# Eight products on zeros left out of the last twenty microseconds of a two-block transformer kernel

## The edit

The definition of `warm_tail` and its eight calls are taken out. The six calls of `warm_start` stay, and so does everything else.

```diff
             def warm_start(c):
                 warm(psG)
 
-            def warm_tail(i):
-                pe.wait_ge(s_silu, STEP0[-1])
-                warm(psG)
-
...
             d_ff(1, 1)
-            warm_tail(0)
             c_xT(3)
             d_q(0, 1)
             d_q(1, 1)
             c_scores(3)
-            warm_tail(1)
             d_v2(1)
-            warm_tail(2)
-            warm_tail(3)
             d_xnT(2)
             d_ff(0, 2)
-            warm_tail(4)
-            warm_tail(5)
             c_pT(3)
             d_ff(1, 2)
             c_av(3)
             d_q(0, 2)
             d_q(1, 2)
-            warm_tail(6)
             d_v2(2)
             d_xnT(3)
             d_ff(0, 3)
             d_ff(1, 3)
             d_q(0, 3)
             d_q(1, 3)
-            warm_tail(7)
             d_v2(3)
```

## The program it belongs to

```python
x = x + jnp.tanh(g_xattn[0]) * _L0_xattn_ref(_layernorm(x, axis=-1), ctx_1024, ...)   # attention over heads, per token
x = x + jnp.tanh(g_ffn[0]) * _L0_ffn_ref(_layernorm(x, axis=-1), ...)                 # 16 experts, 4 chosen per token
x = x + jnp.tanh(g_xattn[1]) * _L1_xattn_ref(_layernorm(x, axis=-1), ctx_1024, ...)   # softmax over 64 context rows
x = x + jnp.tanh(g_ffn[1]) * _L1_ffn_ref(_layernorm(x, axis=-1), ...)

def _L1_ffn_ref(x, U1, V1, b1, U2, V2, b2):
    P = jnp.einsum('bsd,dr->bsr', x, U1)
    H = jax.nn.gelu(jnp.einsum('bsr,rf->bsf', P, V1) + b1)
    Q = jnp.einsum('bsf,fr->bsr', H, U2)
    return jnp.einsum('bsr,rd->bsd', Q, V2) + b2
```

## The kernel as it stood

| what | before |
|---|---|
| median of 3 runs | 114.74 us (114.7 to 115.66) |
| profiled execution, its own time | 114.59 us |
| its span | 112.7 us |
| mean granted TensorE clock | 0.997 |
| TensorE busy (products, weight loads) | 100.8 us, 77.4 us |
| VectorE, ScalarE, GpSimd busy | 81.0, 66.4, 49.9 us |
| all products on zeros (14 calls, 28 passes) | 10.1 us busy, 494 ns mean |
| their share of the chain that ended last | 7% |

### Profiler output for the unedited kernel

One profiled execution on the slowest core, in us unless ns is written; L12 is line 12 of the kernel. 1 busy time (PEld: TensorE's weight loads), 2 busy tenths in 40 slices (PEclk: granted clock), 3 DMA queues, 4 the chain that ended last, 5 costly groups with the idle time before them and its releaser, 6 DMA issues.

```text
span 112.7 us, 1961 instructions
## 1 busy us (share of the span) xinstructions
PE 100.8 (89%) x570; PEld 77.4 (69%) x570; DVE 81.0 (72%) x280; ACT 66.4 (59%) x147; POOL 49.9 (44%) x70
## 2 busy tenths in 40 slices
PE   7997876969989998999989999999999999896880
PEld 6886322344767896768858989988969996673630
DVE  0009795998999999999999999789688754306001
ACT  0337554058754765258495259674879959974450
POOL 6007289763977916979435705170013007202200
PEclk9999999999999999999999999999999999999998
DMA  2969990000000000000000000000000100100101
GB/s 54 399 203 387 314 332 13 0 0 0 3 6 0 3 0 0 0 0 6 3 3 0 0 0 0 6 0 0 0 3 6 47 0 3 47 0 0 47 6 47
DMA packets 5435, 5.45 MB, mean 48 GB/s; under 512 B 912, under 2 KB 4368, under 8 KB 5424
## 3 DMA queue, kind: packets, MB, share of 16 engines
q1 hardware_dynamic: 4848, 4.53, 12.7%
q10 hardware_dynamic: 576, 0.80, 2.0%
HBM read 4.80 MB, written 0.52 MB: 47 GB/s over the span
## 4 chain that ended last, share of the span: by engine, by line
PE 47%; POOL 24%; issue 11%; DVE 9%; ACT 6%; POOLq 0%; DVEq 0%; ACTq 0%
PE psY L1347 9%; PE psG L1170 7%; POOL prod L254 6%; POOL prod L245 6%; PE psU L1309 6%; PE psL L1397 6%; PE psG L1296 6%; POOL folded L329 3%; POOL folded L317 2%; PE psL L1404 2%; ACT ff L1052 2%; PE psC L1330 2%; POOL rstdB L300 2%; POOL w_down L354 2%; DVE psQ L455 2%
## 5 line engine op out<-in xcount | busy, mean ns | idle before, releaser
L1347 PE MATMUL psY<-w_down,hid 128*128 128x128 f32 x128 | 16.9, 276 | 0.5 <-DVE hid L635 0.5
L1309 PE MATMUL psU<-xnTB,w_up 128*128 128x256 f32 x64 | 16.8, 386 | 0.2
L1296 PE MATMUL psG<-xnTB,w_gate 128*128 128x256 f32 x64 | 16.9, 386 | 0.1
L1347 PEld LDWEIGHTS psY<-w_down,hid 128*128 128x128 f32 x128 | 15.6, 192 | 1.0 <-issue 0.8
L1030 ACT ACTIVATE gated<-psG 128x512 f32<-128x512 f32 x16 | 9.6, 598 | 10.9 <-PE psG L1296 10.8
L300 POOL TENSOR_TENSOR rstdD<-mvD,neg_half 128x2 f32<-128x2 f32 x4 | 2.8, 702 | 25.0 <-DVE mvD L433 25.0
L254 POOL TENSOR_TENSOR prod<-attn,kv 128x1024 f32<-128x1024 f32 x4 | 9.4, 2358 | 9.8 <-DVE attn L484 9.8
L1309 PEld LDWEIGHTS psU<-xnTB,w_up 128*128 128x128 f32 x64 | 11.2, 190 | 2.9 <-issue 1.8
L245 POOL TENSOR_TENSOR prod<-q,kv 128x1024 f32<-128x1024 f32 x4 | 9.4, 2346 | 7.2 <-ACT q L972 7.2
L1296 PEld LDWEIGHTS psG<-xnTB,w_gate 128*128 128x128 f32 x64 | 11.2, 190 | 2.0 <-issue 1.0
L627 DVE TENSOR_TENSOR glu<-gated,psU 128x512 f32<-128x512 f32 x16 | 10.7, 666 | 1.0 <-PE psU L1309 1.0
(11 more groups left out here) (162 smaller groups left out, 216.9 us busy)
## 6 DMA issues: line engine op xcount, KB each, us to landing
X<-in_x SPq DMA_DIRECT2D x4, 128.0 KB, 6.5
w_gate<-in_experts_in SPq DMA_DIRECT2D x1, 512.0 KB, 7.8
w_up<-in_experts_in SPq DMA_DIRECT2D x1, 512.0 KB, 8.6
w_down<-in_experts_out SPq DMA_DIRECT2D x1, 512.0 KB, 8.9
ctxM<-in_ctx_m SPq DMA_DIRECT2D x1, 512.0 KB, 5.6
out<-X SPq DMA_DIRECT2D x4, 128.0 KB, 1.8
w_kv<-in_ctx_kv ACTq DMA_DIRECT2D x1, 384.0 KB, 4.7
w_head<-in_head SPq DMA_DIRECT2D x1, 384.0 KB, 5.5
```

The costliest lines, as they stand in the source:

```text
L1296: ins = T.matmul(psG[:, q * W[c]:(q + 1) * W[c]], w_gate[:, pair * P:(pair + 1) * P], xnT["B"][:, 0:W[c]], start=True, stop=True)
L1309: ins = T.matmul(psU[:, q * W[c]:(q + 1) * W[c]], w_up[:, pair * P:(pair + 1) * P], xnT["B"][:, 0:W[c]], start=True, stop=True)
L1347: ins = T.matmul(psY[:, t * D:(t + 1) * D], hid[:, k % 2, q * W[c] + t * P:q * W[c] + (t + 1) * P], w_down[:, PER_STEP[c] * k + q, :], sta ...
```

## A guess before measuring

The prediction took the kernel, where the change acts, to be bound by a ladder between TensorE and ScalarE. Its terms: 114.74 - 0.2 (zeros gone) + 1.5 (clock fall) = 116.0 us, range 114.4 to 117.1.

## Timing with the edit

New time over old: 1.0141, so slower.

Without the eight products the kernel took 116.37 us (median of 4 executions, 116.21 to 116.53), against 114.72 us for the kernel before in the same comparison (114.57 to 115.66): 1.4% slower, ratio 1.0141 with a 95% interval of 1.0092 to 1.0189. That lies within the predicted range and 0.37 us above the predicted time.

A forecast was written before the change was run, and what follows sets the result against it.

The forecast's parts named there:

- The gain from the zeros themselves: Eight products on zeros, four on the chain that ended last (2.13 us): removing them wins about 0.2 us, clock unchanged.
- the one on the closing product: Closing product behind the second place of zeros: weights loaded at 103.09, start allowed at 103.21, at most 0.1 us won.
- The 0.14 us at the second half of the feed-forward product: Behind the first zeros on the chain: its bank is freed at 99.77, so its start at 99.91 moves 0.14 us at most.
- A fall of the clock as slightly the likelier case: Without zeros, TensorE's clock falls to 1.2 GHz between 99 and 105 us; chance of slower by over 1%: 0.51.
- One round of the ladder pays: If the clock falls, four feed-forward passes cost +0.9 us and two smaller products about +0.3 each: +1.5 us.
- Two such rounds: If the clock falls and both rounds of the ladder, third and last pair of tiles, pay: up to 2.5 us.
- the strongest way to the other side: Remaining products keep TensorE's clock at 1.00 through the gaps, giving 114.5 us; chance of a time within 1%: 0.45.

## Looking back

### Why the prediction was right

**The main cause.** The kernel became 1.4% slower because TensorE's clock fell to 1.2 GHz in the last part. TensorE waits there for other engines in two gaps, of which the products on zeros ("the zeros") filled a part: the first ahead of the feed-forward products of the third pair of tiles (about 95 to 98 us), the second around the closing product of that pair (about 102.5 to 105 us). In the profiled execution without the zeros the granted clock was 0.50 from about 97.6 to 104.4 us, where the kernel before has 1.00; the tail, from the start of the last product ahead of the gaps to the start of the last product of the kernel, took 19.37 us instead of 17.34. In eight traces of this kernel with different sets of the zeros kept, the four in which the clock held show 17.34 us each, and the four in which it fell 18.93 to 19.37 us. With the zeros cut from 256 columns to 16, all instructions and waits in place, three executions of four took 116.25 to 116.58 us, and the one in which the trace shows the clock held took 114.06.

**The gain from the zeros themselves, 0.2 us: the reason was right, the size nothing.** The zeros held 2.13 us of the chain that ended last. I said that nearly all of it comes back at once, since the products behind them wait for something else anyway, and allowed 0.2 us as a gain. The gain is nothing: the tail is 17.34 us with the zeros, with only three of them, and with all of them cut to 16 columns, as long as the clock holds. The step that failed is the one on the closing product. I took the 0.1 us between 103.09, when its weights were loaded, and 103.21, when the chain lets it begin, for time to be won. But the timeline has it begin at 103.10, right behind the copy of qT that it reads, which ended at 103.04 (102.67 + 0.37); 103.21 is only the modelled end of the zeros. With two zeros kept, neither of them in front of it, and the clock at 1.00 there, the closing product began 1.15 us after `d_q` (102.43 to 103.58); with the zeros in front it was 1.16 (101.94 to 103.10). The 0.14 us at the second half of the feed-forward product was not there either. That product waits for the GELU, which itself started at 98.93 behind the load of its function table (97.63 + 1.28 = 98.91) and not behind the zeros, and 0.14 us pass between the end of the GELU and the product without any zeros too (100.12 and 100.26).

**A fall of the clock as slightly the likelier case: right, and too timid.** I gave it about one half. All four executions without the zeros took 116.21 to 116.53 us, with mean clocks of 0.963 to 0.985. I expected the fall between 99 and 105 us; in the trace it came at 97.6, directly behind the first gap. I read the right sign from the rows: the granted clock of 0.50 after the engine's last product, and only some 2.1 busy of 4.8 us left without the zeros. The Trainium skill says of this ("TensorE: Matmul & The Clock Gate", section "What's actually happening") that the default state is throttled and activity releases the throttle. The traces agree where the engine had rested: in the kernel before the clock was at 0.50 by 112.1 us, after a last product that ended at about 110.0, and each of the first ten passes of the kernel took 0.46 us against 0.22 later. 0.50 and 1.00 are the only two levels in any record of this case; the record reads 1.00 from 0 us on and so doesn't show that slow start. The section "HAM oscillation — how this bites in real kernels" of that page of the Trainium skill tells of a clock lost to long waits for a DMA. Here it was lost without one: the longest pause of the engine's products between 92 us and the fall was 0.97 us, which VectorE ended, and in the two microseconds ahead of the fall the engine was busy for 0.68 us, against 1.60 in the same stretch before.

**One round of the ladder pays, 1.5 us: the right mechanism, the size too low.** The ladder is the alternation of TensorE and ScalarE: product, GELU, product, copy, product. I priced four feed-forward passes at +0.9 us and two smaller products, `d_q` and the closing one, at +0.3 us each. Both halves of the feed-forward product, of four passes each, lie on the ladder, since the GELU of the first frees the bank for the second; I priced one. The first half went from 1.13 to 1.89 us, of which 0.67 reached the chain, as the table load in ScalarE had hidden the rest; the second from 1.10 to 2.05 us, which cost 0.95; `d_q` from 0.64 to 1.08 us, which cost 0.44. The closing product paid nothing: the clock was back at 104.4, just ahead of it at 104.84. Sum 2.06 us, against 1.5 predicted. (Two such rounds would be 3.0 us by my prices, not the 2.5 that I named; no trace shows two rounds paying.) With the gain of 0.2 us that was not there, both errors go the same way, 0.7 us in all. That the medians differ by only 1.65 us, close to the 1.3 (1.5 less 0.2) of the forecast, is in part luck: executions also differ ahead of the last part, and the profiled one without zeros was 0.32 us ahead before the first gap.

**What the strongest way to the other side was worth.** That the remaining products keep the clock through the gaps, 114.5 us, happened in none of the four executions without any of the zeros. With some kept it did: with two of the eight in the first gap and one in the second, seven executions took 113.65 to 114.50 us.

**What stays open.** With only the zero in the second gap kept, the clock fell in the first gap in the profiled execution (116.15 us), and nine others took 113.82 to 115.23, four of them with a mean clock of 0.983 to 0.985. So the first gap alone seems to lose the clock seldom, though in the trace without any zeros it was this gap that lost it. Why the clock fell in the first gap is argued from two traces only, and in which gap it fell in the three executions without zeros that have no trace isn't known.

### What to carry to other kernels

An instruction that does nothing and lies on the chain of waits may still be worth its place: before it is taken out, see whether the engine behind it would be waiting for something else anyway (then there is nothing to win) and what the granted clock does when that engine rests. Read the granted clock and the busy share of TensorE by short windows in each gap, not over the whole span: its mean moved only from 0.997 to 0.970 here, and the price was 1.4%. Look at each gap by itself: three products spread over both gaps did what eight did, four around the first gap left the second open (median 115.71 us of ten executions), and one in the second alone was enough in most executions (114.89, against 114.55 with all eight).

### What the runs showed of the hardware that was not expected

The outcome is drawn anew in each execution. The kernel with zeros of 16 columns took 114.06 us once and 116.25 to 116.58 three times; the kernel with four of the eight kept, those around the first gap, ran from 113.83 to 117.16 us. One profile of such a kernel says little of its median.

The clock can fall in the middle of the kernel too, far from the change. In the trace of the kernel with two of the eight zeros kept, both in the first gap, the granted clock fell at about 24 us, and two products of 512 columns there took 3.02 us for their four passes where the kernel before shows 1.96 (windows, then a row of the timeline):

```profile
22.00:24.00 2.00, 1.54 (x8) 1.03 (x8) 1.88 (x6) 1.02 (x4) 1.11 (x2) 1.00 0.00 0
24.00:25.00 1.00, 1.00 (x3) 0.38 (x2) 0.93 (x7) 0.42 (x2) 0.45 (x3) 0.55 0.00 0
```

```profile
23.34 3.02 PE L1245 MATMUL psL<-eoT,wx_c 128*128 128x512 f32 x4
```

The kernel before has executions of 113.78 to 114.34 us with a mean clock at or near 1.000 and others of 114.95 to 115.29 us with 0.982 to 0.985. The same early fall would explain them, but no trace of such an execution of that kernel was taken.

Among the traces with a fall, its place went along with the moment at which the engine became fast at the start of the kernel. The first ten passes on zeros took 3.81 and 3.88 us in the two traces with a fall at 24 and at 106 us, and 4.60 and 4.61 us in the two with the fall at about 97.5. In the four in which the clock held they took 4.39 to 4.61 us, so a slow start alone brings no fall. Since these traces also differ in the zeros kept, that is a pattern and not a cause that was shown.
